# ScalarE makes the row sums and squares of a kernel's second normalization, in place of VectorE's statistics, and four engine queues are reordered

## The chip, the cores and the metric

One core of a Trainium2 chip runs the kernel. The metric is the device time of one launch in microseconds, the median of three runs. TensorE (PE) does the matmuls, VectorE (DVE), ScalarE (ACT) and GpSimd (POOL) the rest, and SyncE (SP) issues most of the transfers.

## The reference

The input is x, 8 batches of 256 rows of 1024 columns. Two gated layers are added to it:

```python
x = x + tanh(g_xattn) * autocorrelation(layernorm(x), ctx, ctx)
x = x + tanh(g_ffn)   * ffn(layernorm(x), W, b, A, B, probs)
# autocorrelation, for each channel: corr = ifft(fft(q) * conj(fft(k))) over the 256 rows;
#   the 11 largest lags, softmax over their values, weighted sum of v shifted by these lags
# ffn: x W^T + b + sum over experts of probs * (x A^T) B^T
# layernorm(x) = (x - mean) / sqrt(var + 1e-5), over the 1024 columns, no scale or shift
```

The second layernorm needs the mean and the variance of every row after the first addition. The change is about how these are made.

## The kernel before

The attention is worked in 16 units: unit u is half of the columns (512) of batch u // 2. The feed-forward part is worked in 16 row tiles: tile j is 128 rows of batch j // 2, all 1024 columns. So the two units of a batch must both be finished before its first row tile can be normalized.

For one unit the steps are these. ScalarE normalizes the queries (`normalize_queries`, L473), GpSimd folds them (`fold_queries`, L1105) and TensorE takes their spectra (`query_spectra`, L225). GpSimd folds the values (`fold_values`, L1112), ScalarE rounds them (`round_values`), GpSimd takes the rest (`rest_of_values`, L1126), TensorE makes the even and odd spectra (`even_values`, `odd_values`) and ScalarE copies them out of PSUM. VectorE multiplies and adds (`score_products`, `score_sums`), TensorE transforms back (`scores`, L260), ScalarE copies the result (`copy_scores`). VectorE then finds the 11 largest (`first_tops`, `top_differences` L807, `last_tops`), the softmax is made by turns (`top_exps`, `top_sums`, `top_logs`, `exp_biases`, `all_exps`), VectorE keeps the chosen ones (`choose`), GpSimd folds them (`fold_weights`, L1155), TensorE transposes them (`turn_weights`) and transforms them in two halves that share one PSUM tile: `even_weights` (L281), then VectorE's `even_products` (L833), then `odd_weights` (L286), then `odd_products`. `product_sums`, TensorE's `outputs` (L291) and VectorE's `add_outputs` (L857) finish the unit: x of that half now holds the first sum.

For one row tile: `normalize_rows` (L543, ScalarE), `turn_rows` (L299, TensorE), `round_rows` (ScalarE), `rest_of_rows` (L875, VectorE), `ffn_rounded` and `ffn_rest` (TensorE), `gated_bias` (L1143, GpSimd) and `add_ffn` (L880, VectorE), after which SP stores the tile and loads the one of four batches later into its place. Its statistics come from `layer_stats` (L865): BN_STATS over each half row after each unit, BN_AGGR after the second, and `row_scales` (L1130) on GpSimd, four small instructions, which gives the reciprocal deviation and the shift. The first normalization already goes another way: `row_sums` and `row_squares` (L451, L461) on ScalarE with an accumulated output, and `query_scales` (L1095) on GpSimd.

At the start the expert weights are added into W in 16 steps (`prepare_weights`, one function of that name on each engine). The feed-forward part can't begin before the sixteenth.

Every engine works through a list written out by hand, in that order and no other, and waits at semaphores. On TensorE a middle part is a loop, `for k in range(3, 11)`, whose pass k holds the rest of unit k, the beginning of unit k + 2 and the row tile k - 3. Ahead of it stands a run-in of units 0 to 2 with the weight steps between them, behind it a run-out. The other lists have the same three parts.

## Time and profile before

| | |
|---|---|
| median of 3 runs | 552.41 us (552.38 to 552.47) |
| profiled execution, its time | 554.81 us |
| profiled execution, its span from first to last instruction | 553.0 us |
| mean granted TensorE clock | 0.973 |
| busy: PE, DVE, ACT, POOL | 498.4, 415.9, 238.2, 264.9 us |

The span is what the rows below count in, from 0. The profiled execution is one run of its own and took 2.4 us more than the median. A granted clock of 1.00 is TensorE's level of 2.4 GHz, half of it is 1.2 GHz, and a number between them for a stretch is a mean over both. Busy shares are shares of the span; an engine that waits in its list at a semaphore is idle, and a row shows that time in brackets, with the instruction that released it.

### The profile page before, as it was taken

What the parts mean: (1) busy time and instruction counts of PE and PEld (TensorE: products, weight loads), DVE (VectorE), ACT (ScalarE), POOL (GpSimd) and SP (SyncE); (2) the same over time, 40 slices, a digit from 0 to 9 for tenths busy, and PEclk for the clock granted to TensorE, in tenths of its full rate; (3) what the DMA queues carried; (4) which work ended last, traced back from release to release, by engine and by line L of the source; (5) the groups of instructions that cost most, each with busy time, mean ns of one, the idle gap of its engine ahead of it and who ended that gap; (6) DMA issues with size and microseconds to landing.
All of it is one profiled execution on the core that took longest, in us unless ns stands there. A gap on an engine that the chain in (4) does not pass through costs nothing.

```text
span 553.0 us, 5687 instructions
## 1 busy us (share of the span) xinstructions
PE 498.4 (90%) x1888; PEld 340.4 (62%) x1888; DVE 415.9 (75%) x771; ACT 238.2 (43%) x349; POOL 264.9 (48%) x237
## 2 busy tenths in 40 slices
PE   0399896897899999999999999999999999979696
PEld 0255462455476767676777776766676767756575
DVE  0149999897989979797979797979796997736410
ACT  3528443653846255634653365535523620410200
POOL 1654927486748373737364645561483810130400
PEclk9999998897999999999999999999999999999699
DMA  7980003033000502040204020312000000000000
GB/s 255 412 329 1 1 0 114 1 114 114 0 1 0 165 27 77 0 183 8 77 0 165 27 76 1 123 68 76 1 38 38 2 19 21 38 39 0 38 39 38
DMA packets 9788, 37.71 MB, mean 68 GB/s; under 512 B 1568, under 2 KB 1568, under 8 KB 8736
## 3 DMA queue, kind: packets, MB, share of 16 engines
q1 hardware_dynamic: 9200, 37.36, 18.3%
q8 instruction: 15, 0.25, 0.2%
q14 instruction: 13, 0.11, 0.1%
q10 hardware_dynamic: 560, 0.00, 0.1%
HBM read 28.97 MB, written 8.39 MB: 68 GB/s over the span
## 4 chain that ended last, share of the span: by engine, by line
PE 79%; DVE 10%; issue 3%; ACT 3%; DMA 2%; POOL 1%; SPq 0%; DVEq 0%; ACTq 0%
PE fo_ps L316 21%; PE fo_ps L323 9%; PE tq_ps L268 5%; PE tq_ps L269 5%; PE vo_ps L295 5%; PE vo_ps L296 5%; PE tq_ps L230 4%; PE fo_ps L219 4%; PE xw_ps L288 3%; PE xw_ps L289 2%; PE xw_ps L278 2%; PE tq_ps L303 2%; DMA prob<-in_value_table 2%; DVE WX L840 2%; PE xw_ps L283 2%
## 5 line engine op out<-in xcount | busy, mean ns | idle before, releaser
L1158 POOL TENSOR_TENSOR prob<-left 128x512 f32<-128x512 f32 x32 | 40.0, 1273 | 114.8 <-DVE left L830 114.8
L316 PE MATMUL fo_ps<-w_hi,xT_r 128*128 128x512 f32 x256 | 87.8, 425 | 2.2 <-ACT xT_r L558 2.2
L316 PE MATMUL fo_ps<-w_lo_r,xT_r 128*128 128x512 f32 x256 | 81.8, 401 | 0.0
L323 PE MATMUL fo_ps<-w_hi,xT_r 128*128 128x512 f32 x256 | 64.6, 404 | 0.0
L316 PEld LDWEIGHTS fo_ps<-w_hi,xT_r 128*128 128x128 f32 x256 | 49.1, 193 | 20.5 <-issue 6.5
L316 PEld LDWEIGHTS fo_ps<-w_lo_r,xT_r 128*128 128x128 f32 x256 | 48.9, 191 | 12.0
L323 PEld LDWEIGHTS fo_ps<-w_hi,xT_r 128*128 128x128 f32 x256 | 47.4, 188 | 12.4 <-issue 1.9
L1147 POOL TENSOR_TENSOR xr<-xr,gbias 128x1024 f32<-128x1024 f32 x16 | 37.8, 2366 | 23.3 <-ACT xhat L551 23.3
L797 DVE MAX8 top<-corr 128x8 f32<-128x256 f32 x64 | 22.5, 413 | 30.9 <-ACT corr L504 30.9
L268 PE MATMUL tq_ps<-inv,QX 128*128 128x256 f32 x128 | 40.3, 398 | 6.0 <-DVE QX L789 5.4
L1118 POOL TENSOR_TENSOR KV<-vt 128x512 f32<-128x512 f32 x16 | 20.4, 1272 | 48.4 <-PE vo_ps L257 36.9
L884 DVE TENSOR_TENSOR xr<-xr,fo_ps 128x1024 f32<-128x1024 f32 x16 | 19.4, 1210 | 31.4 <-PE fo_ps L323 31.4
L504 ACT ACTIVATE corr<-tq_ps 128x1024 f32<-128x1024 f32 x16 | 16.4, 1023 | 59.5 <-PE tq_ps L269 59.5
L269 PE MATMUL tq_ps<-inv,QX 128*128 128x256 f32 x128 | 39.5, 391 | 0.0
L1128 POOL TENSOR_TENSOR KV_r<-KV,KV_r 128x1024 fp32r<-128x1024 f32 x16 | 38.0, 2375 | 2.1 <-ACT KV_r L484 2.1
L520 ACT ACTIVATE prob<-corr,exp_bias 128x256 f32<-128x256 f32 x64 | 27.2, 496 | 25.2 <-DVE exp_bias L824 25.2
L558 ACT ACTIVATE xT_r<-tq_ps 128x1024 fp32r<-128x1024 f32 x16 | 16.4, 1026 | 44.6 <-PE tq_ps L303 44.6
L839 DVE TENSOR_TENSOR WX<-xw_ps,V 128x1024 f32<-128x1024 f32 x16 | 19.5, 1217 | 19.6 <-issue 16.7
L268 PEld LDWEIGHTS tq_ps<-inv,QX 128*128 128x128 f32 x128 | 25.0, 198 | 14.0 <-DVE QX L789 8.2
L295 PE MATMUL vo_ps<-WX,inv 128*128 128x512 f32 x64 | 32.8, 593 | 0.8 <-ACT V L498 0.8
L296 PE MATMUL vo_ps<-WX,inv 128*128 128x512 f32 x64 | 32.7, 592 | 0.0
L527 ACT ACTIVATE WX<-xw_ps,g_t 128x1024 f32<-128x1024 f32 x16 | 17.8, 1115 | 34.4 <-PE xw_ps L278 31.9
(110 smaller groups left out, 1136.7 us busy)
## 6 DMA issues: line engine op xcount, KB each, us to landing
xr<-in_x SPq DMA_DIRECT2D x16, 512.0 KB, 3.9
vt<-in_ctx SPq DMA_DIRECT2D x8, 1024.0 KB, 7.1
out<-xr SPq DMA_DIRECT2D x16, 512.0 KB, 2.6
vl<-in_v_last SPq DMA_DIRECT2D x8, 512.0 KB, 4.6
w_lo<-in_W SPq DMA_DIRECT2D x8, 512.0 KB, 16.1
xr<-in_B SPq DMA_DIRECT2D x1, 1024.0 KB, 12.8
xhat<-in_A SPq DMA_DIRECT2D x1, 512.0 KB, 13.1
gbias<-in_A SPq DMA_DIRECT2D x1, 512.0 KB, 14.2
```

The costliest lines, as they stand in the source:

```text
L219: last = mm(fo_ps[:, q, :], A_sb[a][:, kd * P:(kd + 1) * P], pB[:, a, q * HALF:(q + 1) * HALF], start=(a == 0), stop=(a == 1))
L268: mm(ps, QX[:, 0, cols], inv[:, SC:SC + L], start=True, stop=False)
L269: last = mm(ps, QX[:, 2, cols], inv[:, SS:SS + L], start=False, stop=True)
L295: mm(vo_ps[:, n, :], inv[:, c0:c0 + P], WX[:, p0, :], start=True, stop=False)
L296: last = mm(vo_ps[:, n, :], inv[:, c1:c1 + P], WX[:, p1, :], start=False, stop=True)
L316: mm(fo_ps[:, q, :], xT_hi[:, k, :], wt[:, k, q * HALF:(q + 1) * HALF], start=(k == 0 and wt is w_hi), stop=False)
L323: last = mm(fo_ps[:, q, :], xT_lo[:, k, :], w_hi[:, k, q * HALF:(q + 1) * HALF], start=False, stop=(k == KD - 1))
L520: nc.scalar.activation(prob[:, t, :], corr[:, t, :], ACT.Exp, bias=exp_bias[:, t:t + 1]).then_inc(exp_done, 1)
L797: nc.vector.max(top[:, t, 0:8], corr[:, t, :]).then_inc(top_step, 1)
L1128: ptt(KV_r[:, 0::2, :], KV[:, 0::2, :], KV_r[:, 1::2, :].bitcast(F32), ALU.subtract).then_inc(kv_lo, 1)
L1147: ptt(x_tile(j // 2, j % 2), x_tile(j // 2, j % 2), gbias[:, :], ALU.add).then_inc(gb_added, 1)
L1158: ptt(prob[:, :, f * P:(f + 1) * P], left[:, :, 0:P], left[:, :, P:L], op).then_inc(fold_step, 1)
```

## The change

VectorE's `layer_stats` is removed. ScalarE gets `output_sums(b)` and `output_squares(b)`: for each of the two row tiles of a batch, one pass over the 1024 columns whose accumulated output is minus the mean, and one that accumulates the squares of x less the mean. They start when both units of the batch are added. Both normalizations now use one function `scales` on GpSimd, with three small instructions, in which the sums and the squares are turned into shift and reciprocal deviation in place. The scratch output becomes two tiles, some small tiles are merged (`top_exp` into `top_rel`, `log_sum` into `top_sum`, `g_in` into `g_t`), and nothing else of the arithmetic changes.

The lists of all four engines are written anew. On TensorE unit 0 begins with its odd values; the weight steps stand in other places and `query_spectra(2)` is ahead of `turn_weights(0)`; the loop runs to pass 11, with `query_spectra` ahead of `odd_values`; in the run-out `outputs(15)` stands ahead of `ffn_rounded(13)` and `outputs(14)` behind `turn_weights(15)`. On VectorE `odd_products` and `rest_of_rows` stand earlier and `last_tops` later. On ScalarE `copy_scores` and `normalize_rows` stand earlier, `top_exps` is ahead of `round_rows`, and the new functions have their places. On GpSimd `fold_queries` and `gated_bias` change places in several units, and weight steps move. SP's list stays as it was.

```diff
-LN1_STEPS, LN2_STEPS = 3, 4
+LN_STEPS = 3
...
-            even_values(0)
+            odd_values(0)
             prepare_weights(0)
-            odd_values(0, ve_evac, 1)
+            even_values(0, vo_evac, 1)
             query_spectra(0)
             prepare_weights(1)
             prepare_weights(2)
+            prepare_weights(3)
             scores(0, qp_done, 2)
-            prepare_weights(3)
             prepare_weights(4)
-            even_values(1, vo_evac, 1)
+            prepare_weights(5)
+            even_values(1, ve_evac, 1)
             query_spectra(1, c_evac, 1)
+            prepare_weights(6)
             odd_values(1, ve_evac, 2)
-            prepare_weights(5)
+            prepare_weights(7)
             scores(1, qp_done, 4)
-            prepare_weights(6)
-            prepare_weights(7)
+            query_spectra(2, c_evac, 2)
             turn_weights(0)
+            prepare_weights(8)
             even_weights(0, wf_done, 1)
-            prepare_weights(8)
             prepare_weights(9)
             odd_weights(0, p2e_done, 2)
             even_values(2, vo_evac, 2)
-            query_spectra(2, c_evac, 2)
+            prepare_weights(10)
             odd_values(2, ve_evac, 3)
-            prepare_weights(10)
+            prepare_weights(11)
+            scores(2, qp_done, 6)
+            prepare_weights(12)
             outputs(0, vo_evac, 3)
-            scores(2, qp_done, 6)
             turn_weights(1, p2o_done, 2)
-            prepare_weights(11)
             even_weights(1, wf_done, 2)
-            prepare_weights(12)
             prepare_weights(13)
             odd_weights(1, p2e_done, 4)
             even_values(3, x1_step, 3)
+            query_spectra(3, c_evac, 3)
             odd_values(3, ve_evac, 4)
-            query_spectra(3, c_evac, 3)
             outputs(1, vo_evac, 4)
+            turn_weights(2, p2o_done, 4)
+            even_weights(2, wf_done, 3)
             scores(3, qp_done, 8)
-            turn_weights(2, p2o_done, 4)
+            odd_weights(2, p2e_done, 6)
             prepare_weights(14)
+            even_values(4, x1_step, 6)
+            query_spectra(4, c_evac, 4)
+            odd_values(4, ve_evac, 5)
             prepare_weights(15)
-            even_weights(2, wf_done, 3)
-            even_values(4, x1_step, 6)
-            odd_weights(2, p2e_done, 6)
-            odd_values(4, ve_evac, 5)
-            query_spectra(4, c_evac, 4)
             scores(4, qp_done, 10)
             outputs(2, vo_evac, 5)
             turn_weights(3, p2o_done, 6)
-            for k in range(3, 11):
+            for k in range(3, 12):
...
                 even_values(k + 2, x1_step, 3 * k)
                 odd_weights(k, p2e_done, 2 * (k + 1))
+                query_spectra(k + 2, ft_lo, k - 2)
                 odd_values(k + 2, ve_evac, k + 3)
-                query_spectra(k + 2, ft_lo, k - 2)
                 ffn_rounded(k - 3)
                 scores(k + 2, qp_done, 2 * (k + 3))
                 outputs(k, vo_evac, k + 3)
                 turn_weights(k + 1, p2o_done, 2 * (k + 1))
                 ffn_rest(k - 3)
-            even_weights(11, wf_done, 12)
...
+            ffn_rounded(10)
+            scores(15, qp_done, 32)
             ffn_rest(10)
-            odd_weights(13, p2e_done, 28)
-            scores(15, qp_done, 32)
-            turn_weights(14, p2o_done, 28)
             turn_rows(11, c_evac, 16)
             outputs(13, ve_evac, 16)
+            turn_weights(14, p2o_done, 28)
             ffn_rounded(11)
+            ffn_rest(11)
+            turn_rows(12, ft_lo, 12)
             even_weights(14, wf_done, 15)
-            ffn_rest(11)
             odd_values(15, x1_step, 42)
-            turn_rows(12, ft_lo, 12)
+            ffn_rounded(12)
             odd_weights(14, p2e_done, 30)
-            ffn_rounded(12)
-            outputs(14, vo_evac, 16)
             ffn_rest(12)
             turn_weights(15, p2o_done, 30)
+            outputs(14, vo_evac, 16)
             turn_rows(13, ft_lo, 13)
             even_weights(15, wf_done, 16)
             odd_weights(15, p2e_done, 32)
+            outputs(15, x1_step, 45)
             ffn_rounded(13)
-            outputs(15, x1_step, 45)
             ffn_rest(13)
             turn_rows(14, ft_lo, 14)
...
+            def output_sums(b):
+                act.wait_ge(x1_step, 2 * X1_STEPS * (b + 1))
+                for r in range(2):
+                    if r == 1:
+                        act.wait_ge(sum2_done, 2 * b + 1)
+                    elif b > 0:
+                        act.wait_ge(sq2_done, 2 * b)
+                    nc.scalar.activation(scrap[1][:, :], x_tile(b, r), ACT.Identity, scale=-1.0 / D,
+                                         accum_out=shift[1][:, b, r:r + 1]).then_inc(sum2_done, 1)
+
+            def output_squares(b):
+                act.wait_ge(sum2_done, 2 * (b + 1))
+                for r in range(2):
+                    if r == 1:
+                        act.wait_ge(sq2_done, 2 * b + 1)
+                    nc.scalar.activation(scrap[1][:, :], x_tile(b, r), ACT.Square, bias=shift[1][:, b, r:r + 1],
+                                         accum_out=rstd[1][:, b, r:r + 1]).then_inc(sq2_done, 1)
 
             def double_last(b):
...
             top_logs(3)
+            output_sums(0)
             all_exps(3)
-            prepare_weights(13)
             copy_odd_values(4)
+            output_squares(0)
+            normalize_rows(0)
+            copy_scores(4)
             round_values(5)
-            copy_scores(4)
+            copy_weights(3)
...
+            for k in range(6, 10):
                 all_exps(k)
                 copy_odd_values(k + 1)
+                if k % 2 == 0:
+                    row_sums((k + 2) // 2)
+                    row_squares((k + 2) // 2)
+                else:
+                    output_squares((k - 2) // 2)
+                copy_scores(k + 1)
                 round_values(k + 2)
-                copy_scores(k + 1)
-                if k % 2 == 0:
-                    row_squares((k + 2) // 2)
+                normalize_rows(k - 3)
                 copy_weights(k)
                 normalize_queries(k + 2)
-                normalize_rows(k - 3)
+                top_exps(k + 1)
                 round_rows(k - 3)
                 constant_term(k)
                 copy_even_values(k + 2)
-                if k % 2 == 1:
+                top_logs(k + 1)
+                if k % 2 == 0:
+                    output_sums((k - 1) // 2)
+                else:
                     double_last((k + 3) // 2)
-                top_exps(k + 1)
-                top_logs(k + 1)
-                if k % 2 == 1:
-                    row_sums((k + 3) // 2)
             all_exps(10)
...
-            all_exps(14)
-            copy_even_values(15)
             copy_scores(15)
             round_rows(11)
+            output_sums(6)
+            output_squares(6)
             copy_weights(14)
+            normalize_rows(12)
             top_exps(15)
-            normalize_rows(12)
             round_rows(12)
+            copy_odd_values(15)
...
             round_rows(13)
             constant_term(15)
+            output_sums(7)
+            output_squares(7)
             normalize_rows(14)
...
-            def layer_stats(u):
-                b, h = u // 2, u % 2
-                dve.wait_ge(x1_step, X1_STEPS * (u + 1))
-                for r in range(2):
-                    nc.vector.bn_stats(stats[:, b % 2, r, h, :], x_half(u)[:, r, :]).then_inc(stats_done, 1)
-                if h == 1:
-                    dve.wait_ge(stats_done, 2 * (u + 1))
-                    for r in range(2):
-                        nc.vector.bn_aggr(mv[:, b, r, :], stats[:, b % 2, r, :, :]).then_inc(mv_done, 1)
...
-            last_tops(1)
             prepare_weights(8)
             top_sums(1)
+            even_products(0)
+            prepare_weights(9)
+            last_tops(1)
+            exp_biases(1)
             odd_products(0)
-            product_sums(0)
-            exp_biases(1)
             score_products(2)
             score_sums(2)
-            prepare_weights(9)
+            product_sums(0)
+            prepare_weights(10)
             choose(1)
+            prepare_weights(11)
+            first_tops(2)
             add_outputs(0)
-            prepare_weights(10)
-            first_tops(2)
-            prepare_weights(11)
...
-            for k in range(8, 13):
+            for k in range(8, 12):
                 first_tops(k)
                 add_outputs(k - 2)
                 top_differences(k)
                 even_products(k - 1)
+                rest_of_rows(k - 4)
                 add_ffn(k - 5)
-                rest_of_rows(k - 4)
+                top_sums(k)
+                odd_products(k - 1)
+                exp_biases(k)
+                score_products(k + 1)
                 last_tops(k)
-                top_sums(k)
-                layer_stats(k - 2)
-                score_products(k + 1)
-                exp_biases(k)
                 score_sums(k + 1)
-                odd_products(k - 1)
                 product_sums(k - 1)
                 choose(k)
+            first_tops(12)
+            add_outputs(10)
+            top_differences(12)
+            even_products(11)
...
+            def scales(b, n, squared, step):
+                done = LN_STEPS * b
+                pool.wait_ge(squared, 2 * (b + 1))
+                nc.gpsimd.tensor_scalar(rstd[n][:, b, :], rstd[n][:, b, :], 1.0 / D, EPS, ALU.mult, ALU.add
+                                        ).then_inc(step, 1)
+                pool.wait_ge(step, done + 1)
+                ptt(rstd[n][:, b, :], rstd[n][:, b, :], minus_half[:, :], ALU.pow).then_inc(step, 1)
+                pool.wait_ge(step, done + 2)
+                ptt(shift[n][:, b, :], shift[n][:, b, :], rstd[n][:, b, :], ALU.mult).then_inc(step, 1)
+
             def query_scales(b):
-                done = LN1_STEPS * b
-                pool.wait_ge(sq_done, 2 * (b + 1))
-                nc.gpsimd.tensor_scalar(var_eps[0][:, b, :], row_sq[:, b, :], 1.0 / D, EPS, ALU.mult, ALU.add
-                                        ).then_inc(ln1_step, 1)
-                pool.wait_ge(ln1_step, done + 1)
-                ptt(rstd[0][:, b, :], var_eps[0][:, b, :], minus_half[:, :], ALU.pow).then_inc(ln1_step, 1)
-                pool.wait_ge(ln1_step, done + 2)
-                ptt(shift[0][:, b, :], minus_mean[:, b, :], rstd[0][:, b, :], ALU.mult).then_inc(ln1_step, 1)
+                scales(b, 0, sq_done, ln1_step)
+
+            def row_scales(b):
+                scales(b, 1, sq2_done, ln2_step)
...
+            fold_queries(2)
             fold_weights(0)
             fold_values(2)
+            prepare_weights(1)
+            rest_of_values(2)
+            prepare_weights(2)
             prepare_weights(3)
-            rest_of_values(2)
-            fold_queries(2)
+            prepare_weights(4)
+            prepare_weights(5)
             fold_weights(1)
-            prepare_weights(4)
+            prepare_weights(6)
             fold_values(3)
-            prepare_weights(5)
-            prepare_weights(6)
             rest_of_values(3)
+            fold_queries(3)
             prepare_weights(7)
-            fold_queries(3)
+            fold_weights(2)
             fold_values(4)
-            fold_weights(2)
+            query_scales(2)
             rest_of_values(4)
-            row_scales(0)
+            fold_queries(4)
...
+            fold_values(8)
+            fold_weights(6)
+            query_scales(4)
+            rest_of_values(8)
+            fold_queries(8)
+            fold_values(9)
+            fold_weights(7)
+            row_scales(2)
+            gated_bias(3)
+            rest_of_values(9)
+            fold_queries(9)
+            fold_values(10)
+            fold_weights(8)
+            query_scales(5)
+            rest_of_values(10)
+            fold_queries(10)
+            gated_bias(4)
+            fold_values(11)
+            fold_weights(9)
+            row_scales(3)
+            rest_of_values(11)
+            fold_queries(11)
+            gated_bias(5)
+            fold_values(12)
+            fold_weights(10)
+            query_scales(6)
             rest_of_values(12)
```

## Rows read from the trace of the kernel before

**Rows 1.** The page's first part: busy time of each engine.

```profile
PE 498.4 (90%) x1888; PEld 340.4 (62%) x1888; DVE 415.9 (75%) x771; ACT 238.2 (43%) x349; POOL 264.9 (48%) x237
```

**Rows 2.** Windows: stretch, length, busy per engine, granted clock, DMA share, GB/s.

```profile
22.00:80.00 58.00, 54.13 (x162) 31.33 (x163) 42.95 (x87) 28.50 (x45) 30.79 (x27) 1.00 0.32 119
80.00:154.20 74.20, 59.94 (x189) 35.02 (x187) 65.76 (x131) 40.57 (x61) 51.69 (x47) 0.91 0.19 64
154.20:371.60 217.40, 217.34 (x880) 154.75 (x879) 188.12 (x360) 105.44 (x156) 120.62 (x108) 1.00 0.18 64
371.60:460.00 88.40, 86.94 (x353) 61.34 (x352) 76.57 (x140) 38.12 (x55) 39.12 (x32) 1.00 0.08 30
460.00:553.00 93.00, 80.05 (x311) 57.92 (x310) 39.99 (x54) 13.90 (x18) 14.45 (x14) 0.91 0.07 29
```

**Rows 3.** Waits of TensorE, longest first: total us, times, longest us.

```profile
PE vo_ps L239 <- POOL KV_r L1128: 22.7, 1, 22.7
PE xw_ps L288 <- DVE WX L840: 9.7, 6, 5.0
```

**Rows 4.** Groups by line, statistics and sums: busy us, mean ns.

```profile
L869 DVE BATCH_NORM_STATS2 stats<-xr 128x6 f32<-128x512 f32 x32 | 20.4, 679 | 0.1
L873 DVE BATCH_NORM_AGGREGATE mv<-stats 128x2 f32<-128x12 f32 x16 | 2.2, 182 | 0.3
L466 ACT ACTIVATE scrap<-xr,minus_mean 128x1024 bf16<-128x1024 f32 x16 | 18.3, 1144 | 0.3
L458 ACT ACTIVATE scrap<-xr 128x1024 bf16<-128x1024 f32 x16 | 16.8, 1051 | 6.9 <-DMA xr<-in_x 6.5
L458 ACT ACTIVATION_READ_ACCUMULATOR scrap<-xr 128x1 f32 x16 | 3.0, 188 | 0.0
```

**Rows 5.** The chain that ended last: start us, us, what.

```profile
499.89 7.46 PE fo_ps L316 x32
...
531.36 3.74 PE fo_ps L323 x16
...
548.65 1.22 DVE xr L884
```

**Rows 6.** Timeline of VectorE: the small subtraction of `top_differences` at four times.

```profile
88.16 4.84 DVE L809 TENSOR_TENSOR top_rel<-top 128x44 f32<-128x44 f32 x1
...
122.33 0.79 DVE L809 TENSOR_TENSOR top_rel<-top 128x44 f32<-128x44 f32 x1
...
230.43 0.20 DVE L809 TENSOR_TENSOR top_rel<-top 128x44 f32<-128x44 f32 x1
...
258.69 0.20 DVE L809 TENSOR_TENSOR top_rel<-top 128x44 f32<-128x44 f32 x1
```

**Rows 7.** Timeline of GpSimd about the first three of them.

```profile
89.39 2.33 POOL L1128 TENSOR_TENSOR KV_r<-KV,KV_r 128x1024 fp32r<-128x1024 f32 x1
91.68 1.25 POOL L1152 TENSOR_TENSOR w_lo_r<-w_lo,w_hi 128x512 fp32r<-128x512 f32 x1
...
123.02 1.27 POOL L1110 TENSOR_TENSOR oq<-qh 128x512 f32<-128x512 f32 x1
...
230.51 2.36 POOL L1147 TENSOR_TENSOR xr<-xr,gbias 128x1024 f32<-128x1024 f32 x1 [2.83 <-ACT xhat L551]
232.82 1.30 POOL L1109 TENSOR_TENSOR eq<-qh 128x512 f32<-128x512 f32 x1
```

**Rows 8.** Timeline of TensorE at the marks of the walk, idle time ahead in brackets.

```profile
95.33 2.07 PE L288 MATMUL xw_ps<-WX,tab 128*128 128x512 f32 x2 [5.04 <-DVE WX L840]
...
131.57 1.22 PE L268 MATMUL tq_ps<-inv,QX 128*128 128x256 f32 x2 [4.01 <-DVE QX L789]
...
496.41 2.08 PE L288 MATMUL xw_ps<-WX,tab 128*128 128x512 f32 x2 [2.50 <-DVE WX L840]
...
517.95 1.97 PE L303 MATMUL tq_ps<-tab,xhat 128*128 128x128 f32 x8 [3.43 <-ACT xhat L551]
521.03 1.22 PE L316 MATMUL fo_ps<-w_hi,xT_r 128*128 128x512 f32 x2 [1.11 <-ACT xT_r L558]
```

415 lines of the change are left out of this document (200 added, 215 removed).

## The prediction

> **What bounds the kernel now.** The page comes first: TensorE is busy for 498 of 553 us and no other engine passes 416 [rows 1], so the question is where TensorE is not working. The windows by stage answer it [rows 2]. From 154.2 to 371.6, the loop, TensorE is busy for 217.34 of 217.40 us at full clock. Nothing done to another engine can shorten this stretch; it can only lengthen it. What can be won lies at both ends. In the run-in (22 to 154.2) TensorE idles 3.9 + 14.3 us, of which 0.7 lies ahead of its first matmul, so 17.4; and the clock of the second part is 0.91, a loss of 0.09 x 74.2 = 6.7 us. That is 24 us above the bare matmuls. In the stretch from 460 on it idles 13 us, of which 553.0 - 548.65 = 4.35 are the last addition and the store [rows 5], and the clock is 0.91 again. Between them (371.6 to 460) only 1.5 us are idle. The waits then say who is late: first the folded values at the start (22.7 us, untouched by the change), then `odd_weights` for `even_products` (9.7 us in six waits, [rows 3]); the second longest single wait is that of `scores` for `score_sums`, 4.01 us at 131.57 [rows 8]. All of them are late hand-overs in the order of the queues, not a lack of VectorE as such.
>
> **The statistics.** VectorE loses 20.4 + 2.2 = 22.6 us [rows 4], 1.4 a unit. ScalarE gains 16 sums at 1.05 + 0.19 and 16 squares at 1.14 + 0.19, together 41 us [rows 4]; its load goes from 238 to 279 us, half of the span. In the loop both are hidden: a pass is 258.69 - 230.43 = 28.3 us [rows 6], VectorE has 188.12 / 217.4 x 28.3 = 24.5 us of work in one and will have 23.1, ScalarE 13.7 and will have 16.3. So the removal as such earns nothing there. Its one place on the path is the end: tile 14 can't start before the statistics of the last batch. `layer_stats(15)` costs 2 x 0.68 + 2 x 0.18 = 1.7 us between `add_outputs(15)` and `row_scales(7)`; the four passes on ScalarE cost 2 x 1.24 + 2 x 1.33 = 5.1. With the old order 3.4 us would be added to TensorE's 3.43 us wait at 517.95 [rows 8]. The new list covers it. Now the chain from the end of `outputs(15)` to `turn_rows(14)` takes the 3.74 us of `ffn_rest(13)`, which lies beside it, and the wait: 7.2 us. The new one takes 7.2 - 1.7 + 5.1 = 10.6 (one GpSimd step fewer is not counted). Since `outputs(15)` moves ahead of `ffn_rounded(13)`, 7.46 + 3.74 = 11.2 us of matmuls [rows 5] stand beside it. That cover has 0.6 us to spare; without it the end would be 3.4 us later.
>
> **The end.** What pays for the cover is `outputs(15)` itself. It now follows `odd_weights(15)` directly, and four VectorE operations of a whole tile, 1.2 us each like the one at 548.65 [rows 5] and overlapping a little, lie between them: a new wait of 4.6 us, right behind the one for `even_products(15)`, which stays at 2.3 (2.50 now, [rows 8]). I walked the four lists from `even_weights(12)` on. The waits left are 1.2 (`even_weights(13)` for its copy), 0.3, 0.2, 2.3, 4.6 and twice 1.1 for `round_rows(14)` and `(15)`, 10.8 us in all; the old ones in the same stretch are 1.5 + 13.0 - 4.35 = 10.1 [rows 2, 5] less 0.4 ahead of `even_weights(12)`, 9.7. The clock decides: it fell behind the waits of 2.50 us and of 3.43 and 1.11 [rows 8], which cost at most 0.09 x 93 = 8.4 us [rows 2]; the times of the matmuls behind these waits sum to 6.6. In the new list the clock should fall once, at 2.3 and 4.6: 4.3. So 15.1 against 16.3, a gain of 1, from a loss of 2 (clock as before) to a gain of 5 (no fall). `output_sums(6)` and `output_squares(6)` stand on ScalarE ahead of `copy_weights(14)` and hold it for 5 us, but `even_weights(14)` comes 4.3 us later still, behind `ffn_rounded(11)` and `ffn_rest(11)`; without that cover the cost is up to 5. `output_sums(5)` ahead of `top_logs(13)` and `output_sums(0)` ahead of `all_exps(3)` (2.5 us each) finish before VectorE reaches `exp_biases(13)` and `choose(3)`.
>
> **The run-in.** Here the reordering does its work. The largest wait, 5.04 us at 95.33 [rows 8], had its cause in `top_differences(2)`: a subtraction of 44 columns that took 4.84 us [rows 6], from 88.16 to 93.0, exactly until GpSimd's run of operations ended at 92.93 [rows 7]. `even_products(1)` stood behind it. By my walk TensorE reaches `odd_weights(1)` at 88.7 in the new order, `top_differences(2)` is ready as GpSimd ends `fold_values(3)`, and 0.7 us of wait are left. Ten waits are left in the new run-in by the walk, each made from the durations of the same operations in the old one: `query_spectra(2)`, now next to `scores(1)`, for `copy_scores(1)` 1.1; `odd_weights(0)` 0.9; `even_weights(1)` 1.1; `odd_weights(1)` 0.7; `outputs(1)`, whose `copy_odd_values(3)` is queued behind `all_exps(2)` and `double_last(2)`, 1.4; `even_weights(2)` 1.1; `even_values(4)` and `query_spectra(4)` 1.3, since ScalarE does `row_sums(2)` and `row_squares(2)` in one piece ahead of `round_values(4)`; `scores(4)` 3.7 (4.01 now, at 131.57, [rows 8]: eleven VectorE steps still lie ahead of it); `even_weights(3)` 1.1; `even_values(5)` and `odd_weights(3)` 1.6. Sum 14.0. The clock fell twice in the old run-in, behind 5.04 and 4.01, for 6.7 us, so 3.3 a fall; one fall is left.
>
> The third term is the collision of rows 6 and 7. Operations of VectorE that read two tiles from SBUF wait while GpSimd works. In the new order three of them are ready inside a GpSimd run: `top_differences(1)` in `fold_values(2)` and a weight step, 1.1 us; `exp_biases(1)` in four weight steps of 1.23, 0.7 to 3.1, of which 0.5 are hidden; `top_differences(3)` in `fold_queries(4)` and two weight steps, 0 to 3.6. How many boundaries VectorE misses is not fixed: at 88.16 it missed two, at 122.33 it got in at the first, 123.05 [rows 6, 7]. The bounds are 0 and 7.3; I take 3.5, about one boundary missed in each. The Trainium skill's page "SBUF — State Buffer", section "SBUF: two separate sides", has an exclusive lock for one whole instruction there; by that the wait is one GpSimd operation at most and this term about 1, the time 545. The row of 4.84 us [rows 6], which ran past the ends of two operations to that of a third, speaks against it.
>
> New run-in: 14.0 + 3.3 + 3.5 = 20.8, against 17.4 + 6.7 = 24.1: a gain of 3.3. The walk's own mark for `ffn_rounded(0)`, 143.7 before clock and collisions, gives 143.7 + 3.3 + 3.5 = 150.5 against 154.2, a gain of 3.7. I take 4. The weight steps end at about 120 in both orders, so the bias, loaded after them by SP, still lands ahead of `scale_bias`, within 1 us.
>
> **Sum.** 4 + 1 = 5 us off. The profiled execution (554.8, span 553.0) would be near 550 (span 548); it lies 2.4 above the median of the runs, and I take the 5 off the median: 552.4 - 5 = 547.5.
>
> **Rivals.** (a) The collisions miss the path and the clock stays up at `scores(4)`: the walk's bare 154.2 - 143.7 = 10.5 us in the run-in, and 1 at the end, 541 within 2. For it: 122.33, where the wait was 0.6. Against: 88.16. 0.14. (b) The new waits eat the gain: with the collisions at their upper bound `ffn_rounded(0)` starts at 143.7 + 3.3 + 7.3 = 154.3, the run-in gains nothing, and with 1 us less at the end the time is 551.4, with 2 us more there 554.4. 0.1. (c) Slower, by one mechanism in the loop. GpSimd's `gated_bias` now follows `fold_queries` directly in units 6, 7 and 10 to 13. Now `top_differences` runs at 230.43, before both [rows 6, 7]. In the new order `fold_queries` starts, by the walk, 1.1 us ahead of `top_differences`; if VectorE gets in between the two folds nothing is lost, but if it misses both boundaries it waits until `gated_bias` ends, at the end of 1.3 + 1.3 + 2.36 us of work [rows 7], and `even_products` starts 2.1 us late against a slack of 0.6: 1.5 us a unit, 9 in six units, 552.4 - 5 + 9 = 556. It decides against the change once four units are hit. For it: 88.16. Against: at 122.33 VectorE got in exactly between the two folds. 0.1. (d) ScalarE, in one of its 5 us pieces, makes a copy late in the loop, 0.5 us or more a pass over eight passes: 4 or more, 552 to 556. Against: 12 of 28.3 us stay free in a pass. 0.04. My forecast has 0.62, with its own range 543.5 to 551. The Trainium skill's rule of one instruction, cited above, would exclude (c).
>
> **Numbers.** Range 541 to 552.5: it takes in the unknown collisions (0 to 7.3) and the clock, and leaves out most of (c) and (d) and the edge of (a). This kernel's measurement can't tell less than about 0.2%, 1.1 us, from nothing. Faster: 0.62 + 0.14, less a little, 0.75; same 0.11, from (b) and the edges of (c) and (d); slower 0.14.
>
> **What would show it.** Step by step: TensorE 100% busy from `ffn_rounded(0)` to pass 11 and 28.3 us a pass (if not, (c) or (d); for (c) `top_differences` with 2 us or more in each of six units); `ffn_rounded(0)` starting near 150; `odd_weights(1)` with under 1.5 us of wait; a wait of 3 us or more at `scores(4)` with slow matmuls behind; `turn_rows(14)` without a wait and 4.6 us ahead of `outputs(15)`. The prediction is wrong if a wait that I took for hidden is not: above all `scores(2)` and `scores(4)`, which stand behind the longest VectorE chains, or the first values landing later.

## The result: 542.9 us, 1.7% faster

The changed kernel takes 542.90 us in the median of 4 runs (541.84 to 543.95), against 552.39 us (552.26 to 552.47) before. The ratio is 0.9828, 95% interval 0.9809 to 0.9848. The forecast was 547.5 in a range of 541 to 552.5. Its profiled execution took 543.15 us, span 541.3, mean granted clock 0.989.

The page of the kernel after, first part (engine, busy us, share, instructions), answers to [rows 1]:

```profile
PE 487.4 (90%) x1888; PEld 336.1 (62%) x1888; DVE 395.1 (73%) x723; ACT 275.4 (51%) x413; POOL 269.5 (50%) x229
```

The windows of the kernel after, by the same stages as [rows 2] (run-in, loop, passes behind it, end):

```profile
22.00:80.00 58.00, 54.97 (x170) 32.53 (x171) 43.50 (x90) 30.29 (x48) 33.19 (x29) 1.00 0.30 118
80.00:147.30 67.30, 55.31 (x180) 31.77 (x179) 60.83 (x117) 42.53 (x66) 51.03 (x43) 0.97 0.21 71
147.30:362.70 215.40, 215.40 (x881) 155.09 (x880) 181.47 (x343) 126.86 (x190) 124.04 (x104) 1.00 0.18 64
362.70:450.00 87.30, 86.06 (x357) 62.16 (x356) 70.65 (x122) 40.54 (x63) 36.45 (x30) 1.00 0.08 31
450.00:541.30 91.30, 75.71 (x306) 54.52 (x304) 36.15 (x53) 23.53 (x33) 16.48 (x13) 0.95 0.07 29
```

The second stage is 6.9 us shorter (67.3 for 74.2), the fourth 1.1 and the last 1.7. The third, TensorE 100% busy in both kernels, is 2.0 us shorter, which the prediction had ruled out: "nothing done to another engine can shorten this stretch". The waits of TensorE, longest first (total, times, longest), against [rows 3]:

```profile
PE vo_ps L255 <- POOL KV_r L1162: 22.6, 1, 22.6
PE vo_ps L295 <- DVE WX L891: 5.5, 2, 5.0
PE xw_ps L283 <- ACT WX L534: 5.2, 5, 1.2
PE xw_ps L288 <- DVE WX L876: 4.9, 4, 2.5
PE tq_ps L268 <- DVE QX L825: 4.3, 2, 3.8
```

The waits at `odd_weights` (L288) fell from 9.7 us to 4.9, and a new one stands at `outputs` (L295). The timeline of the kernel after at the marks of the walk answers to [rows 8]:

```profile
90.27 1.12 PE L288 MATMUL xw_ps<-WX,tab 128*128 128x512 f32 x2 [0.79 <-DVE WX L876]
...
125.81 0.70 PE L268 MATMUL tq_ps<-inv,QX 128*128 128x256 f32 x2 [3.81 <-DVE QX L825]
...
486.16 1.13 PE L288 MATMUL xw_ps<-WX,tab 128*128 128x512 f32 x2 [2.50 <-DVE WX L876]
...
493.19 2.08 PE L295 MATMUL vo_ps<-WX,inv 128*128 128x512 f32 x2 [5.04 <-DVE WX L891]
...
510.34 1.03 PE L303 MATMUL tq_ps<-tab,xhat 128*128 128x128 f32 x8
512.49 0.73 PE L316 MATMUL fo_ps<-w_hi,xT_r 128*128 128x512 f32 x2 [1.11 <-ACT xT_r L565]
```

`odd_weights(1)` waits 0.79 us where it waited 5.04, and behind it there is no slow pair. `scores(4)` still waits 3.81. `turn_rows(14)`, which waited 3.43, comes at 510.34 with no bracket: the cover holds with 0.6 us to spare, for `normalize_rows(14)` ended at 509.7. The price stands at 493.19, a wait of 5.04 us. The granted clock behind those two waits is shown by two windows of the kernel after:

```profile
493.20:499.50 6.30, 6.30 (x9) 2.73 (x10) 0.00 (x0) 0.00 (x0) 0.00 (x0) 0.57 0.01 3
...
125.80:130.70 4.90, 4.89 (x15) 4.03 (x16) 3.36 (x3) 2.04 (x2) 3.58 (x5) 0.65 1.00 355
```

TensorE was at 1.2 GHz for most of both stretches, after 5.0 and 3.8 us of standing still.

### The profile page after: what moved, and what is told of

Read it like the earlier page. It is cut to its first block, busy times and chain, and to the rows that moved or that the text cites. A ratio compares the mean times of both kernels' runs of the same rounds, so it can differ in the third digit from the quotient of the medians.

```text
span 541.3 us, 5702 instructions
## 1 busy us (share of the span) xinstructions
PE 487.4 (90%) x1888; PEld 336.1 (62%) x1888; DVE 395.1 (73%) x723; ACT 275.4 (51%) x413; POOL 269.5 (50%) x229
## 4 chain that ended last, share of the span: by engine, by line
PE 82%; DVE 6%; ACT 4%; issue 3%; DMA 2%; POOL 2%; SPq 0%; DVEq 0%; ACTq 0%; POOLq 0%
PE fo_ps L316 22%; PE fo_ps L323 10%; PE vo_ps L295 6%; PE vo_ps L296 5%; PE tq_ps L268 5%; PE tq_ps L269 5%; PE tq_ps L227 5%; PE fo_ps L216 3%; PE xw_ps L288 2%; PE xw_ps L283 2%; PE xw_ps L278 2%; PE tq_ps L303 2%; PE xw_ps L289 2%; DMA prob<-in_value_table 2%; PE xw_ps L284 2%
## 5 line engine op out<-in xcount | busy, mean ns | idle before, releaser
L316 PE MATMUL fo_ps<-w_hi,xT_r 128*128 128x512 f32 x256 | 80.5, 396 | 2.7 <-ACT xT_r L565 2.2
L316 PE MATMUL fo_ps<-w_lo_r,xT_r 128*128 128x512 f32 x256 | 79.0, 390 | 0.0
L323 PE MATMUL fo_ps<-w_hi,xT_r 128*128 128x512 f32 x256 | 62.5, 396 | 0.0
L316 PEld LDWEIGHTS fo_ps<-w_hi,xT_r 128*128 128x128 f32 x256 | 47.8, 188 | 14.7 <-ACT xT_r L565 2.7
L323 PEld LDWEIGHTS fo_ps<-w_hi,xT_r 128*128 128x128 f32 x256 | 47.4, 188 | 10.1 <-issue 0.5
L268 PE MATMUL tq_ps<-inv,QX 128*128 128x256 f32 x128 | 39.2, 388 | 4.3 <-DVE QX L825 4.3
L295 PE MATMUL vo_ps<-WX,inv 128*128 128x512 f32 x64 | 34.8, 627 | 7.1 <-DVE WX L891 5.5
L255 PE MATMUL vo_ps<-KV_r,vtab_hi 128*128 128x512 f32 x32 | 18.9, 589 | 22.6 <-POOL KV_r L1162 22.6
L269 PE MATMUL tq_ps<-inv,QX 128*128 128x256 f32 x128 | 39.0, 387 | 0.0
L565 ACT ACTIVATE xT_r<-tq_ps 128x1024 fp32r<-128x1024 f32 x16 | 16.4, 1024 | 42.7 <-PE tq_ps L303 42.7
L296 PE MATMUL vo_ps<-WX,inv 128*128 128x512 f32 x64 | 33.7, 608 | 0.0
L1143 POOL TENSOR_TENSOR eq<-qh 128x512 f32<-128x512 f32 x16 | 20.5, 1282 | 24.8 <-ACT qh L486 20.6
```

Of the source, the lines that this page charges most:

```text
L268: mm(ps, QX[:, 0, cols], inv[:, SC:SC + L], start=True, stop=False)
L269: last = mm(ps, QX[:, 2, cols], inv[:, SS:SS + L], start=False, stop=True)
L295: mm(vo_ps[:, n, :], inv[:, c0:c0 + P], WX[:, p0, :], start=True, stop=False)
L296: last = mm(vo_ps[:, n, :], inv[:, c1:c1 + P], WX[:, p1, :], start=False, stop=True)
L316: mm(fo_ps[:, q, :], xT_hi[:, k, :], wt[:, k, q * HALF:(q + 1) * HALF], start=(k == 0 and wt is w_hi), stop=False)
L323: last = mm(fo_ps[:, q, :], xT_lo[:, k, :], w_hi[:, k, q * HALF:(q + 1) * HALF], start=False, stop=(k == KD - 1))
```

## The experiments

Each was timed beside the kernel before; its medians there were 552.1 to 552.3 us, with single runs up to 556.8, so differences below some 1.5 us between two experiments are read from traces and not from medians. The kernel after was timed with the result only, so where an experiment is set against its 542.9 the two were not run side by side.

### Where xT lies

The loop's gain had a candidate. By removing `top_exp` and `log_sum` and adding a second scratch tile, the change moved the first byte of `xT` in each partition 1824 bytes on: 2048 more for the scratch tile, 192 and 32 less for the other two, each tile taking a multiple of 32 bytes. Counted from the first tile of the list it began at 198368, which is 96 beyond a multiple of 128, and now begins at 200192, a multiple of 128. First the kernel after with xT alone moved by 32 bytes:

```diff
         xhat = sb("xhat", [P, D])
+        g_t = sb("g_t", [P, 2])
         xT_room, xT = whole_and_split("xT", [P, 2, KD, P])
...
+        minus_half = sb("minus_half", [P, 2])
         gbias = sb("gbias", [P, D])
...
-        minus_half = sb("minus_half", [P, 2])
-        g_t = sb("g_t", [P, 2])
```

> The kernel after the change, with two of its small tiles moved so that xT, the stationary operand of the feed-forward matmuls, begins 32 bytes later (at a multiple of 32 bytes that is none of 64, as it did in the kernel before); no instruction and no order is changed. Theory of the address: part of the gain comes from where xT lies. A pair of matmuls in ffn_rounded took 0.4665 us before and 0.4535 after, 16 pairs in each of 16 row tiles, and ffn_rest lost 0.07 of its 3.73 us: 0.28 us a row tile. With xT shifted the pair goes back to 0.466, ffn_rounded to 7.47 and the whole kernel gets 4.5 us slower than after, about 547.4 us. Rival, the order: the pair is quicker since VectorE no longer reads x1 beside these matmuls, or by anything else that the new orders did; then the shift changes nothing, 542.9 us, and the pair stays at 0.4535.

Measured: 547.33 us (546.80 to 548.18), ratio to before 0.9896 (0.9866 to 0.9926). No instruction differs from the kernel after, and it is 4.4 us slower. (`gbias`, behind `xT`, moves too, but no matmul of this part reads it; `xhat` stays.) Then the kernel before with the opposite move:

```diff
+        pad = sb("pad", [P, 8])
         xhat = sb("xhat", [P, D])
```

> The kernel before, with an unused tile of 32 bytes ahead of xhat, so that xhat, xT and gbias begin at a multiple of 64 bytes. Theory of the address: the pair of matmuls goes from 0.4665 to 0.4535 us, the pass of the loop from 28.27 to about 27.9, and the kernel from 552.4 to about 547.9 us with no part of the change made. Rival, the order: nothing changes, 552.4 us.

Measured: 549.07 us (546.17 to 550.82), ratio 0.9928 (0.9900 to 0.9955): 3.2 us won with not one instruction of the change, where the theory had 4.5. The matmuls of `ffn_rounded` between 160 and 450 us, minimum/median/maximum ns, in the kernel before:

```profile
L316 PE MATMUL fo_ps<-w_lo_r,xT_r x166: 389/396/397, 159.7 to 439.0; 128*128 128x512 f32 x166
```

in the kernel after:

```profile
L316 PE MATMUL fo_ps<-w_lo_r,xT_r x166: 389/389/398, 175.7 to 449.4; 128*128 128x512 f32 x166
```

in the kernel after with xT shifted by 32:

```profile
L316 PE MATMUL fo_ps<-w_lo_r,xT_r x160: 392/396/397, 176.0 to 437.2; 128*128 128x512 f32 x160
```

and in the kernel before with xT moved:

```profile
L317 PE MATMUL fo_ps<-w_lo_r,xT_r x166: 387/389/398, 159.8 to 436.9; 128*128 128x512 f32 x166
```

The median goes with the address and not with the order. The rows of a timeline hold these matmuls in pairs; from one pair's start to the next it is 0.467 us in the mean at 396 and 0.455 at 389, and `ffn_rounded` starts every 28.27 us in a pass against 28.00 (28.03 in the kernel before with xT moved).

Which multiple counts was asked by two more, the one with xT at 64 beyond a multiple of 128:

```diff
+        minus_half = sb("minus_half", [P, 2])
+        g_t = sb("g_t", [P, 2])
         xT_room, xT = whole_and_split("xT", [P, 2, KD, P])
...
-        minus_half = sb("minus_half", [P, 2])
-        g_t = sb("g_t", [P, 2])
```

> The kernel after with xT 64 bytes later: a multiple of 64 but not of 128, where it was a multiple of 128. Theory: 64 bytes are what counts; nothing changes, 389 ns and 542.9 us. Rival: 128 bytes are, then it is like the shift by 32: 396 ns, 547.4 us.

Measured: 547.12 us (545.91 to 548.49), median matmul 394 ns, pair step 0.467, pass 28.26. My theory fell and the rival held: 64 bytes are not enough, 128 are wanted. The other moved the moving operands:

```diff
+        g_t = sb("g_t", [P, 2])
         w_hi = sb("w_hi", [P, KD, D], F32R)
...
+        minus_half = sb("minus_half", [P, 2])
         xr = sb("xr", [P, RING, 2, D])
```

> The kernel after with two small tiles moved so that w_hi and w_lo, the moving operands of the feed-forward matmuls, begin at an odd multiple of 32 bytes, and xT stays at a multiple of 64. Theory, drawn from the shift of xT: it is the stationary operand's address that counts; nothing changes, the median matmul of ffn_rounded stays at 389 ns, 542.9 us. Rival: any operand off a multiple of 64 bytes costs as much; then 396 ns or more, a pass of 28.27 us or more and 547.4 us or later.

Measured: 547.33 us (546.85 to 548.06), median matmul 395 ns, pair step 0.467. This one doesn't tell what it was meant to: the two tiles ahead put xT itself at 64 beyond a multiple of 128, which costs 4.2 us by the run above. What it does say is that w_hi and w_lo at 32 beyond a multiple of 64 cost nothing on top. Whether shifted weights alone would cost anything stays open.

### The two parts of the change, one at a time

The kernel before with the sums and squares on ScalarE, all lists as before:

```diff
-            layer_stats(0)
...
+            output_sums(0)
...
+            output_squares(0)
...
             fold_values(5)
+            row_scales(0)
```

(All 16 `layer_stats` are out and the eight sums and squares in ScalarE's list. `row_scales` has three steps, as in the kernel after, and `row_scales(0)` moves behind `fold_values(5)` on GpSimd; nothing else changes its place in a list. xT is 32 beyond a multiple of 128, on the slow side as before.)

> The kernel before with its orders of instructions kept, but the sums and squares made by ScalarE in place of VectorE's statistics (with the tiles that this needs; xT keeps its address within 64 bytes). What I forecast of this part alone: nothing in the loop (pass 28.27 us as before), in the run-in at most a microsecond either way since VectorE loses work there, and at the end the way from the last output of row half 15 to turn_rows(14) grows from 7.2 to 10.6 us with only ffn_rest(13), 3.74 us, beside it: 3.4 us more wait, with the clock's fall perhaps 5. 555 to 558 us, 556 likeliest. Rival: the statistics on VectorE cost the most of the 9.5 us by themselves; then this kernel is at 546 to 549 us in spite of the end.

Measured: 555.62 us (553.43 to 556.76), ratio 1.0050 (1.0031 to 1.0069). The rival falls. The timeline of this kernel against 517.95 in [rows 8]:

```profile
520.36 1.97 PE L299 MATMUL tq_ps<-tab,xhat 128*128 128x128 f32 x8 [6.43 <-ACT xhat L565]
```

6.43 for 3.43: 3.0 us more wait at `turn_rows(14)`, where 3.4 had been worked out, and the median is 3.3 higher, inside the range expected.

The kernel after with `layer_stats` back on VectorE, all new lists kept (xT at a multiple of 128):

```diff
-                else:
-                    output_squares((k - 2) // 2)
...
                 top_sums(k)
+                layer_stats(k - 2)
```

> The kernel after with its new orders, but with VectorE's statistics over halves back in place of ScalarE's sums and squares (xT's address as after). By my account the orders and not the sums make the gain: in the loop nothing (VectorE has 8 us to spare in a pass of 28), in the run-in 0 to 1.5 us lost, since each layer_stats stands 1.4 to 1.8 us ahead of first products and top steps, and at the end the path from the last outputs to turn_rows(14) is shorter than the cover, so nothing. 542.9 to 545, 543.8 likeliest. Rival: the time that VectorE got back is the gain; then this kernel loses over half of the 9.5 us, above 547.5 us.

Measured: 545.33 us (543.43 to 547.21), ratio 0.9861 (0.9827 to 0.9896). With xT as in this kernel, the old lists with VectorE's statistics take 549.1, the new lists with them 545.3, the new lists with ScalarE's sums 542.9. So the sums cost 3.3 us in the old lists and seem to save 2.4 in the new, more than the 1 expected; but the two runs lie within each other's spread (543.43 to 547.21 and 541.84 to 543.95), and how much of the 2.4 is the statistics isn't shown. The traces differ by 1.4 us in their spans. `odd_weights(2)` waits 2.03 us at 111.70, but a wait of 1.06 at `even_values(4)` goes for it, and `scores(4)` starts at 125.88, as in the kernel after (125.81). About it the clock is at half from 124.7 to 131.5 in this execution, and from 126.6 to 130.0 in that of the kernel after: `outputs(2)` starts 1.1 us later, `ffn_rounded(0)` at 148.41 in place of 147.26, and the distance stays within 0.3 us to the end. That is a loss of the clock, which the statistics may have brought on or not.

### The run-in: what kept top_differences

```diff
-            prepare_weights(4)
             fold_values(3)
-            prepare_weights(5)
-            prepare_weights(6)
             rest_of_values(3)
-            prepare_weights(7)
             fold_queries(3)
+            prepare_weights(4)
+            prepare_weights(5)
+            prepare_weights(6)
+            prepare_weights(7)
```

> The kernel before with four of GpSimd's weight steps of the run-in (4 to 7) put behind its fold_queries(3); all else as before. Theory of the collision: VectorE's exp_biases and top steps (4.84 us for a step of some 0.8 us) stood still while GpSimd ran one step after the other, and this made the 5.04 us wait at odd_weights(1) and the slow clock behind it. With the steps elsewhere that wait falls to 1.5 us or less and no slow clock follows: ffn_rounded(0) starts 2 to 6 us earlier and the kernel takes 546.5 to 550.5 us. Rival: the steps meet other short VectorE instructions in their new place, or the wait was TensorE's order (odd_weights(1) with nothing ahead to cover it): ffn_rounded(0) within 1 us of 154.1, 552.3 us.

Measured: 549.34 us (548.12 to 549.93), ratio 0.9932 (0.9906 to 0.9957). The three rows of its timelines that matter, VectorE's first:

```profile
88.29 1.18 DVE L809 TENSOR_TENSOR top_rel<-top 128x44 f32<-128x44 f32 x1
...
96.41 2.08 DVE L854 TENSOR_TENSOR WX<-WX 128x1024 f32<-128x1024 f32 x1
98.41 2.29 DVE L855 TENSOR_TENSOR WX<-WX 128x1024 f32<-128x1024 f32 x1
```

TensorE's:

```profile
91.80 1.12 PE L288 MATMUL xw_ps<-WX,tab 128*128 128x512 f32 x2 [1.39 <-DVE WX L840]
...
107.79 1.22 PE L268 MATMUL tq_ps<-inv,QX 128*128 128x256 f32 x2 [2.70 <-DVE QX L789]
```

and GpSimd's:

```profile
96.15 6.92 POOL L1152 TENSOR_TENSOR w_lo_r<-w_lo,w_hi 128x512 fp32r<-128x512 f32 x4
```

The subtraction took 1.18 us for 4.84, the wait 1.39 for 5.04, and the clock from 91.8 to 96 was 1.00. That is the forecast of the theory. At `outputs(1)` TensorE is 5.4 us ahead (101.42 for 106.82), but over half of the gain went back: the four steps met `product_sums(1)` in their new place, and there both engines lost, GpSimd's four took 6.92 us for 4 x 1.25, VectorE's two 4.4 for 2 x 1.2, and `scores(3)` waits 2.70 us. `ffn_rounded(0)` starts at 151.87 for 154.14, 2.3 us earlier.

### The end

`outputs(15)` back behind `ffn_rounded(13)`, all else as after:

```diff
-            outputs(15, x1_step, 45)
             ffn_rounded(13)
+            outputs(15, x1_step, 45)
```

> The kernel after with TensorE's outputs(15) back behind ffn_rounded(13), the place it had before; all else as after. The account of the end: the kernel after pays a wait of 5.0 us and some 2.6 us of slow clock at outputs(15), and none at turn_rows(14). Here ffn_rounded(13), 7.3 us, covers the products, so those 7.6 us go; but behind outputs(15) only ffn_rest(13), 3.7 us, covers the 10.6 us to turn_rows(14): a wait of 6.9 us and a slow stretch of about 3 behind it. 2.3 us slower than after, 545.2 us; range 544 to 546.5. Rival: the move of outputs(15) gave nothing, since either place pays for one gap of the same worth: 542.9 within a microsecond.

Measured: 544.72 us (543.94 to 546.10), 1.8 us slower than after, inside the range expected. Its timeline has the wait of the account at its place:

```profile
508.65 1.97 PE L303 MATMUL tq_ps<-tab,xhat 128*128 128x128 f32 x8 [6.51 <-ACT xhat L558]
```

The squares of the last batch made twice, then those of the seven batches before it:

```diff
-                for r in range(2):
+                for r in [0, 1] * (2 if b in TWICE else 1):
```

> The kernel after with the squares of the last batch alone computed twice: 2.67 us more on the way from the last outputs to turn_rows(14), of which the cover has 0.6 to spare. 2.1 us slower than after, 545.0 us, and TensorE waits 2.1 us at turn_rows(14), perhaps with a slow stretch of up to 1 us behind it. Rival: the cover has more to spare than I read (the matmuls ahead were slowed by the clock), then nothing changes: 542.9 us.

Measured: 545.92 us (544.87 to 546.27), 3.0 slower. `turn_rows(14)` waits 1.80 us, so the cover had 2.67 - 1.80 = 0.9 to spare. The clock stayed up behind this wait and fell behind the one of 1.11 us that follows it at `ffn_rounded(14)`, which alone has no such effect in the kernel after; from 511.1 to 520.4 it was 0.82, about 1.6 us more. So a wait of 1.80 us cost nearly twice its length.

> The kernel after with the squares of batches 0 to 6 computed twice by ScalarE (the same values again): 2.67 us more in each of seven batches, 18.7 us in all. My account: ScalarE is busy 51% and has 12 us to spare in a pass of 28, so it costs nothing where it lies in the loop; 542.9 to 543.9 us. Rival: work added to ScalarE is late at once, because TensorE waits for its copies (5.2 us at even_weights): then each batch costs 1 us or more and the kernel takes 548 to 560 us.

Measured: 545.62 us (544.14 to 547.70), 2.7 slower; the expectation was missed. Two waits of this kernel are not in the kernel after:

```profile
PE vo_ps L238 <- DVE xr L903: 1.1, 1, 1.1
...
PE tq_ps L305 <- ACT xhat L562: 0.9, 1, 0.9
```

The first is at 140.43, in the run-in: the doubled squares of batch 0 keep `scale_bias` until 130.07 (128.65 in the kernel after), and `copy_scores(4)` behind it is late. The second is at 459.90, `turn_rows(12)`, whose rows stand on ScalarE behind `output_squares(6)`. A pass of the loop still takes 28.00 us. So batches 1 to 5 hide 2.67 us each, and batches 0 and 6 don't. The two waits are 2.0 of the 2.7 us. Of `output_squares(6)` the prediction said that the matmuls ahead hide it; it is hidden with under 2 us to spare.

### A kernel that beats both

The chain of the last unit stands bare for 8.4 us in the kernel after, while 7.7 us of `ffn_rounded(12)` and `ffn_rest(12)` that need none of it run ahead of it:

```diff
-            ffn_rounded(12)
+            ffn_rounded(12, range(4))
             odd_weights(14, p2e_done, 30)
-            ffn_rest(12)
+            ffn_rounded(12, range(4, KD))
             turn_weights(15, p2o_done, 30)
...
             even_weights(15, wf_done, 16)
+            ffn_rest(12, [0])
             odd_weights(15, p2e_done, 32)
+            ffn_rest(12, [1])
             outputs(15, x1_step, 45)
...
-            round_rows(13)
             constant_term(15)
+            round_rows(13)
...
-            add_ffn(12)
...
-            rest_of_rows(13)
             odd_products(15)
             product_sums(15)
+            add_ffn(12)
+            rest_of_rows(13)
```

> The kernel after with the matmuls of row tile 12 spread over the gaps of the end: ffn_rounded(12) cut in two with odd_weights(14) between the halves, and the two halves of ffn_rest(12) behind even_weights(15) and behind odd_weights(15), in place of ffn_rest(12) whole ahead of turn_weights(15); VectorE adds row tile 12 and subtracts for 13 behind the last product sums. The work is the same. By the account of the end the last weights' steps form one chain of latencies, 0.5 + 0.4 + 2.5 + 5.0 us of it bare, while 7.7 us of matmuls that need none of it lie ahead of it. Spread, they leave 0.4 + 0.5 + 3.0 us bare and less of a slow clock: outputs(15) starts at about 489 in place of 493.2, and the kernel takes 536 to 539.5 us, 538.5 likeliest. Rival: other steps of VectorE or ScalarE are late in their new places (add_ffn(12) and rest_of_rows(13) behind the product sums keep ffn_rounded(13) and ffn_rest(13) waiting), and the kernel is within 1 us of 542.9 or slower.

Measured: 539.78 us (538.93 to 540.49), ratio 0.9756 (0.9722 to 0.9790), 3.1 us below after; the interval of the forecast is missed by 0.3. `outputs(15)` starts at 490.45 with 3.18 of wait. `outputs(14)` waits 1.78 us, not 0.4: VectorE's first product sum took 2.52 us beside GpSimd's `gated_bias`, where 1.23 is usual. I took that wait for one of order and tried, on top of this kernel, two things at once:

```diff
-            ffn_rounded(12, range(4))
+            ffn_rounded(12, range(2))
             odd_weights(14, p2e_done, 30)
-            ffn_rounded(12, range(4, KD))
+            ffn_rounded(12, range(2, KD))
...
+            even_products(14)
             last_tops(15)
             exp_biases(15)
-            even_products(14)
```

> The kernel with the matmuls of row tile 12 spread, and on top of it VectorE's even_products(14) ahead of last_tops(15) and exp_biases(15), with ffn_rounded(12) cut behind two of its eight blocks in place of four. The wait at outputs(14) was 1.8 us there, and is one of VectorE's: its products of row half 14 stood behind 2.5 us of steps for half 15. Moved, odd_weights(14) starts near 464 in place of 465.6 and the wait at outputs(14) goes to 0.5: 1.3 us less, 538.5 us. Rival: half 15's own chain (top sums, weights fold, turn_weights(15)) then is 2.4 us late and holds TensorE for as long: 539.8 us or 0.5 more.

Measured: 542.77 us (542.46 to 543.34), ratio 0.9814 (0.9785 to 0.9843): 3.0 slower than without it, and neither theory had that size. The spans of the two traces differ by 3.5 us, and `outputs(14)` starts 1.8 us later here (475.76 for 473.97). The timelines of VectorE and GpSimd show where that comes from:

```profile
467.49 1.23 DVE L869 SCALAR_TENSOR_TENSOR left<-left,prob 128x1024 f32<-128x1024 f32 x1 [1.85 <-ACT prob L530]
...
471.11 1.31 DVE L893 TENSOR_TENSOR WX<-WX 128x1024 f32<-128x1024 f32 x1
472.35 3.35 DVE L894 TENSOR_TENSOR WX<-WX 128x1024 f32<-128x1024 f32 x1
```

```profile
471.29 3.33 POOL L1171 TENSOR_TENSOR xr<-xr,gbias 128x1024 f32<-128x1024 f32 x1
```

Half of it is of the rival's kind: with its steps moved back, unit 15's `choose` (L869) waits 1.85 us for ScalarE, so the product sums begin at 471.11 for 470.26, 0.85 us later. The other half is a collision. `gated_bias` alone takes 2.37 us, a product sum 1.22. The first sum ends at 472.42, `gated_bias`, begun beside it, 2.20 us behind that, and the second sum another 1.08 us behind `gated_bias`, as if the three had run one after the other. In the kernel without this change `gated_bias` begins before both sums and only one of the engines loses: the first sum ends 1.08 us behind it, and the pair of sums takes 3.65 us for 4.59 here. `outputs(14)` then waits 3.27 us, and the matmuls behind it fall to half clock (1.90 and 1.89 us for two where 1.02 is usual); behind the 1.78 of the other kernel they don't. What the cut of `ffn_rounded(12)` does by itself was not tried.

## Why the prediction was right, and where it was lucky

The forecast was 5 us and the measurement 9.5. With xT on the slow side, as it was before, the changed kernel takes 547.3: **the change of functions and lists gives about 5.0 us, and the address of xT the other 4.4.** (Taken the other way round, with xT moved first, the address gives 3.2 and the change 6.2; the difference is within the spread of these runs.) The step that failed is the one on the loop. "Nothing done to another engine can shorten this stretch" holds for the engines, but the duration of a matmul was taken as given, and a change of the tile list altered it: 0.27 us a row tile, 16 row tiles. The trace of before had one hint, unread: the same matmul had a minimum of 389 ns and a median of 396. The time came out inside the range of 541 to 552.5 because the range was left wide for the collisions; nothing in it stood for the address.

That the other 5 came out so near is luck: it is a sum of two steps that were both off by 3, one too low and one too high. The marks below come from traces.

- **Run-in: forecast 4, measured 7 (6.9 in the profile).** `ffn_rounded(0)` starts at 154.1 to 154.6 in three kernels with the old run-in, and at 146.1 to 147.4 in eight with the new one, 7.6 us apart in the mean, against 150.5 in the forecast and 143.7 for the bare walk. The walk itself was good: `odd_weights(1)` 0.79 (0.7), `outputs(1)` 1.54 (1.4), `even_values(4)` and `query_spectra(4)` 1.42 (1.3), `scores(4)` 3.81 (3.7). All waits of the new run-in sum to 14.4 (14.0), and the one that the walk didn't have was `scores(2)`, 0.45 us. Mis-sized were what I put on top: the clock behind `scores(4)` cost 5.24 - 3.46 = 1.8 us (the time of its 16 matmuls here and at full clock), not 3.3, and the collisions under 2, not 3.5.
- **The collisions.** The three that I feared, `top_differences(1)`, `exp_biases(1)` and `top_differences(3)`, took these times in the timeline of VectorE after:

```profile
61.88 0.51 DVE L845 TENSOR_TENSOR top_rel<-top 128x44 f32<-128x44 f32 x1
...
67.82 1.10 DVE L860 SCALAR_TENSOR_TENSOR exp_bias<-top_sum,top 128x4 f32<-128x4 f32 x1
...
115.62 1.31 DVE L845 TENSOR_TENSOR top_rel<-top 128x44 f32<-128x44 f32 x1
```

and GpSimd beside them:

```profile
61.04 1.29 POOL L1156 TENSOR_TENSOR KV<-KV,vl 128x512 f32<-128x512 f32 x1
...
67.61 1.29 POOL L1173 TENSOR_TENSOR w_lo_r<-w_lo,w_hi 128x512 fp32r<-128x512 f32 x1
...
115.59 1.27 POOL L1144 TENSOR_TENSOR oq<-qh 128x512 f32<-128x512 f32 x1
```

  All three end within 0.1 us of the end of the one GpSimd operation that they met, though GpSimd began its next one at once each time. Without a collision the subtraction takes 0.20 us and the bias 0.15; so they lost 0.3, 0.95 (of which 0.5 was to be hidden) and 1.1, together 1.9. I had counted one missed boundary in each; they missed none. Here the Trainium skill's page "SBUF — State Buffer", section "SBUF: two separate sides", with its lock for a whole instruction, sized the term better than my bounds did, and the rows above and those of `gated_bias` agree with it. The 4.84 us of [rows 6], past two ends, don't, and the kernel before has a second one, past the end of a copy at 62.12 to the end of the next operation at 63.36:

```profile
61.68 1.74 DVE L809 TENSOR_TENSOR top_rel<-top 128x44 f32<-128x44 f32 x1
```

  Both come again, within 0.05 us, in the two other kernels with the old run-in. What decides between getting in at the first end and at a later one is open.
- **The bias: wrong, and covered.** The prediction let the bias, loaded after the weight steps, land ahead of `scale_bias`. Its load was issued at 122.88 for 119.13 before, and ScalarE stood for it:

```profile
128.65 1.15 ACT L544 ACTIVATE gbias<-gbias,g_t 128x1024 f32<-128x1024 f32 x1 [3.32 <-DMA gbias<-in_b]
```

  It cost TensorE next to nothing only since `scores(4)` was late itself: `copy_scores(4)` behind it, at 131.25, still waited 0.32 us for TensorE.
- **The end: forecast a gain of 1, measured a loss of 2.** New waits from `even_weights(13)` on are 1.24, 0.49, 0.49, 0.39, 2.50, 5.04 and twice 1.1, 12.4 us (forecast 10.8), and the clock took 2.7 behind `outputs(15)`, 6.3 us at 0.57 (forecast 4.3): 15.1 together, as forecast, by two errors that cancel. It is the old side that was too dear. The profiled execution of before had a slow pair at 496.41 [rows 8]. The kernel with GpSimd's steps moved has the old end too, and there the same wait of 2.50 us was followed by a pair of 1.13 us. The windows behind this wait, in the kernel before and in that one (granted clock third from the end):

```profile
496.40:502.80 6.40, 6.39 (x18) 3.99 (x19) 5.00 (x6) 0.00 (x0) 0.00 (x0) 0.76 0.00 0
...
494.00:500.40 6.40, 6.33 (x24) 4.51 (x25) 6.23 (x8) 0.00 (x0) 0.00 (x0) 1.00 0.00 0
```

  The latter runs from `ffn_rounded(12)` to `ffn_rounded(15)` in 59.7 us, the profiled execution of before in 62.4. The timed runs say the same of the whole: of the 21 of the kernel before that were timed beside the first experiments, the nine with a granted clock of 0.981 took 551.5 to 552.3 us, the five with 0.973, that of the profiled execution, 553.0 to 555.4. I counted against the old end a slow stretch that the median run doesn't have. So the old end is worth 9.7 + 6.6 - 2.7 = 13.6, and 1.5 us are lost. (The bound given for the case of the clock as before, a loss of 2, was itself a slip: 10.8 + 6.6 against 16.3 is 1.1.) Whole traces say 2: the three kernels with the new lists and xT on the slow side take 398.0 to 398.3 us from `ffn_rounded(0)` to the end of the span, the one with the old end 396.0.
- **The statistics: right.** Hidden in the loop; the chain to `turn_rows(14)` 3.4 us longer (3.0 measured, with the old lists); the cover with 0.6 us to spare (0.6 by the trace, 0.9 by the doubled squares).
- **The rivals.** (c), `gated_bias` ahead of `top_differences` in six units, didn't happen: the 16 small subtractions of the kernel after have a median of 302 ns and a maximum of 1526 (unit 13; 1370 in unit 12, under 310 in the others of the six), and the loop has no idle time of TensorE. (b) and (d) didn't either. (a), 541, is where the time nearly came out, but for a reason that is not (a)'s.

Sum of the parts, all measured: 7 - 2 + 4.4 = 9.4, against 9.5. Each part is known to some half a microsecond, so the sum is no closer than that.

## What to carry to other kernels

Adding or removing a small tile moves every tile behind it: print the addresses of the operands of the busiest matmuls before and after, and compare the median duration of the same matmul in both traces before crediting a gain to an order. Take clock losses from more than one execution, for the profiled one may hold a slow stretch that the median doesn't. Where a step leaves a chain bare at the end, cut the matmuls that lie ahead of it into pieces and put these between its links; but check which GpSimd operation the moved VectorE steps then meet.
